# Deformable convolution on one core: the gather loop of GpSimd without its pauses

### What does this kernel compute?

```python
# _L0_conv_ref: offsets and masks by a 3x3 convolution to 27 channels
om = conv(x, w_offset) + b_offset
dy, dx, mask = om[:, 0:18:2], om[:, 1:18:2], sigmoid(om[:, 18:])
py, px = dy + row + ky - 1, dx + column + kx - 1
cols = bilinear_gather(x, py, px) * mask       # 9 taps, 4 corners each
out = einsum('bckhw,ock->bohw', cols, w_conv) + b_conv
return relu(batch_norm(out))

# the whole
x = x + _L0_conv_ref(_gn(x), ...)
x = x + _L1_conv_ref(_gn(x), ...)              # plain 3x3, 128 -> 128
```

### What does the change do?

GpSimd no longer waits for a landing after each third item. All gathers of an item count on the item's own semaphore, so ACT and DVE have one wait less for each third item. What is left to hold GpSimd back are the indices and the places in `g`.

```diff
-PAUSE_EVERY, PAUSE_UNIT = 3, 1
-
...
-def pauses_to(c, i):
-
-    n = first_item(c) + i + 1
-    return n // PAUSE_EVERY if n % PAUSE_EVERY == 0 and n < first_item(ALL) - 1 else 0
...
 def landed(c, i):
 
-    return 16 * sum(len(items(e)[i]) - (1 if pauses_to(e, i) else 0) for e in range(c + 1) if i < len(items(e)))
+    return 16 * sum(len(items(e)[i]) for e in range(c + 1) if i < len(items(e)))
...
-        paused = sem("paused")
...
                         pl.wait_ge(lerped, units_before(c - 1, used + 1) * LERP)
-                    for n, (k, t) in enumerate(units):
+                    for k, t in units:
                         pl.indirect_dma_start(
                             out=g[:, k, t].rearrange("p q c -> p (q c)"), out_offset=None, in_=tab_d,
                             in_offset=bass.IndirectOffsetOnAxis(ap=idx[:, c % 2, t, k:k + 1], axis=0),
-                        ).then_inc(paused if n == PAUSE_UNIT and pauses_to(c, i) else gathered[i], 16)
-                    if pauses_to(c, i):
-                        pl.wait_ge(paused, 16 * pauses_to(c, i))
+                        ).then_inc(gathered[i], 16)
...
             def scale_item(c, i):
                 s = first_item(c) + i
                 act.wait_ge(gathered[i], landed(c, i))
-                if pauses_to(c, i):
-                    act.wait_ge(paused, 16 * pauses_to(c, i))
...
                 dve.wait_ge(gathered[i], landed(c, i))
-                if pauses_to(c, i):
-                    dve.wait_ge(paused, 16 * pauses_to(c, i))
```

### What does the profiler show before the change?

How to read it: one execution, slowest core, us unless ns; L and a number is a source line. 1 busy time by engine, 2 the same in 40 slices (tenths; PEclk the granted TensorE clock), 3 DMA queues, 4 the chain that set the end, 5 groups by cost and what they waited for, 6 DMA issues and landing times.

```text
span 1213.3 us, 10642 instructions
## 1 busy us (share of the span) xinstructions
PE 735.9 (61%) x2380; PEld 352.3 (29%) x2380; DVE 681.2 (56%) x2662; ACT 372.5 (31%) x1026; POOL 668.1 (55%) x731
## 2 busy tenths in 40 slices
PE   6545666456555645655736735756546545557999
PEld 4221222122212212222212312322222212236776
DVE  3454656536546746555746645655545555755764
ACT  3221323423313423323323323332322332434230
POOL 4566465565565556556556556556556556254552
PEclk9775686678687777676766767777767768666999
DMA  7556464465464555455446446456446446260111
GB/s 283 156 164 189 135 192 143 142 182 155 141 192 143 173 157 165 147 156 177 144 147 183 139 146 189 142 146 191 140 144 190 141 142 192 80 176 1 49 49 59
DMA packets 55971, 181.50 MB, mean 150 GB/s; under 512 B 10980, under 2 KB 11492, under 8 KB 55524
## 3 DMA queue, kind: packets, MB, share of 16 engines
q0 software_dynamic: 51840, 169.91, 47.7%
q1 hardware_dynamic: 3780, 10.32, 2.3%
q10 hardware_dynamic: 288, 0.59, 0.1%
HBM read 176.06 MB, written 4.72 MB: 149 GB/s over the span
## 4 chain that ended last, share of the span: by engine, by line
another core or an unknown queue 30%; PE 28%; issue 15%; DVE 13%; ACT 11%; DMA 2%; POOL 1%; ACTq 0%; DVEq 0%; SPq 0%; POOLq 0%
DVE PA L841 8%; ACT PA L617 7%; PE CO L452 6%; PE TP L463 6%; PE OMT L412 6%; DVE acc L841 3%; ACT cols L596 3%; PE TP L535 2%; PE PA L535 2%; PE CO L535 2%; PE CO L438 1%; DMA g<-corner_table,idx 1%; PE OMT L535 1%; PE VU L535 1%
## 5 line engine op out<-in xcount | busy, mean ns | idle before, releaser
L357 POOL DMA_INDIRECT g<-corner_table,idx x648 | 612.7, 946 | 471.7 <-issue 331.9
L841 DVE SCALAR_TENSOR_TENSOR PA<-g,wt,PA 128x128 f32<-128x128 f32 x1296 | 357.9, 349 | 397.2 <-ACT PA L617 253.1
L463 PE MATMUL TP<-ident,acc 128*128 128x128 f32 x648 | 150.5, 354 | 444.9 <-DVE PA L841 211.6
L463 PEld LDWEIGHTS TP<-ident,acc 128*128 128x128 f32 x648 | 86.6, 174 | 592.1 <-DVE PA L841 258.4
L452 PE MATMUL CO<-cols,wcs 128*128 128x384 f32 (+1 forms) x504 | 242.1, 586 | 12.4 <-ACT cols L596 9.3
L617 ACT ACTIVATE PA<-g,wt 128x128 f32<-128x128 f32 x648 | 203.4, 353 | 122.7 <-DVE acc L841 65.4
L412 PE MATMUL OMT<-xn,woff 128*27 128x384 f32 (+2 forms) x450 | 212.3, 587 | 2.6 <-DVE wt L797 1.4
L841 DVE SCALAR_TENSOR_TENSOR acc<-g,wt,PA 128x128 f32<-128x128 f32 x648 | 188.1, 341 | 21.2 <-DVE acc L841 12.0
L596 ACT ACTIVATE cols<-TP 128x384 f32<-128x384 f32 (+1 forms) x217 | 102.0, 470 | 116.2 <-remote 67.9
L452 PEld LDWEIGHTS CO<-cols,wcs 128*128 128x128 f32 x504 | 100.4, 256 | 38.4 <-issue 26.8
L588 ACT ACTIVATE vt<-VU 9x384 f32<-9x384 f32 x24 | 11.5, 479 | 265.7 <-remote 244.5
(11 more groups left out here) (125 smaller groups left out, 509.9 us busy)
## 6 DMA issues: line engine op xcount, KB each, us to landing
g<-corner_table,idx POOLq DMA_INDIRECT x648
out_dram<-x SPq DMA_DIRECT2D x16, 288.0 KB, 2.1
x<-x_dram SPq DMA_DIRECT2D x3, 1152.0 KB, 8.2
wconv<-wconv_dram SPq DMA_DIRECT2D x1, 576.0 KB, 5.3
w<-w_dram SPq DMA_DIRECT2D x1, 576.0 KB
x<-x_dram ACTq DMA_DIRECT2D x1, 384.0 KB, 5.0
x<-x_dram SPq DMA_DIRECT2D x1, 384.0 KB, 4.7
x<-x_dram ACTq DMA_DIRECT2D x1, 192.0 KB, 3.5
```

Of the source, the lines that this page charges most:

```text
L357: pl.indirect_dma_start(out=g[:, k, t].rearrange("p q c -> p (q c)"), out_offset=None, in_=tab_d, in_offset=bass.IndirectOffsetOnAxis(ap=i ...
L463: last = nc.tensor.transpose(TP[s % 2][:, n * P:(n + 1) * P], acc[:, s % SUMS, n, :], ident[:])
L841: nc.vector.scalar_tensor_tensor(acc[:, s % SUMS, n, :] if q == 3 else a, g[:, k, t, q, :], wt[:, c % 2, q, t, k:k + 1], a, ALU.mult, ALU. ...
```

### How long did it take before?

| | |
|---|---|
| time, median of 3 runs | 1217.37 us (1204.52 to 1218.81) |
| profiled execution, own time | 1215.02 us |
| its span | 1213.3 us |
| PE busy | 735.9 us (61%) |
| DVE busy | 681.2 us (56%) |
| POOL (GpSimd) busy | 668.1 us (55%) |
| ACT busy | 372.5 us (31%) |
| queue of the gathers | 51840 packets, 169.91 MB, 47.7% of 16 engines' span |
| chain of waits, largest shares | another core or an unknown queue 30%, PE 28%, issue 15%, DVE 13%, ACT 11% |
| gathers (L357) | x648, 946 ns each, from 16.2 us to 1086.7 us |

### Did it help?

The edit cost 4.8% of the run time.

| | before | after |
|---|---|---|
| median of 10 runs | 1216.62 us (1200.16 to 1222.25) | 1270.85 us (1261.76 to 1280.69) |
| ratio | | 1.048, 95% interval 1.043 to 1.054 |
| span of the profiled execution | 1213.3 us | 1274.1 us |

Without the pauses the kernel is slower: by 54 us between the medians, and by 4.8% in the ratio, which sets the undisturbed runs of each kernel against each other and leaves out those of a slower state of the chip (the quotient of the medians is 1.045).

What follows compares the result with a forecast made beforehand. Engines waiting for instruction fetches held behind unbroken gathers were to bound the kernel: 36 + 18 = 54 us a chunk instead of 45 us, up to 200 us over 22 chunks, taken as 170 us, giving 1385 us (1250 to 1470 us).

Steps and rivals of the forecast that it cites:

- what GpSimd saves reaches nobody: Gather stage: time saved on GpSimd without pauses only lengthens its wait for indices, since DVE, ACT and PE close the loop.
- 4.5 us a chunk: GpSimd in the gather stage: saving from taking out three pauses of 1.5 us each beyond the normal gap.
- a longer wait for indices: GpSimd at a chunk's start: its 9 us wait for indices made by DVE would grow by the time saved.
- the 9 us at the start of the next one: GpSimd at a chunk's start: waits 9 us for indices, which DVE makes only after item 2 of the chunk before.
- two stalls that ended beside the end of a pause: Stalls ending at 514.91 and 617.18 us, beside pause ends at 514.77 and 616.63 us, read as fetches released by drains.
- instruction fetches: Stalls of DVE, ACT and PE: claimed to be fetches that get through only when the gathers' traffic drains.
- 36 us to the end of the stall: Each chunk: a fetch asked for in the burst waits 34 us of issue and about 2 us of landing.
- 18 us of work behind it: Each chunk: work left from the stall's end to the next indices, taken from 573.63 to 591.43 us of before.
- 170 us after a discount: Whole kernel: growth over 22 full chunks, cut from up to 200 us because some fetches are met between bursts.

### Why was the prediction right on the direction and wrong on the size?

**The main cause.** The kernel got slower by 54 us (1216.62 to 1270.85 us) because the pauses had cut the runs of gathers, and in a longer run the semaphore increments of the other engines are held back for longer. Without pauses GpSimd issues 24 gathers in 30 us; the three transposes of PE that ACT waits for ended at 921.42 us, and ACT could go on only at 939.73 us, 4.4 us after the run's end. The idle time of ACT before that copy rose from 265.7 to 412.4 us (the sum of the times by which the copy started behind its transposes from 166.4 to 249.4 us), and DVE, which sums behind ACT and makes the indices for GpSimd's next chunk, was idle before its sums for 53.9 us more, most of the 60.8 us between the two profiled executions. With the pause made longer by 1.25 us that idle time of ACT fell to 54.2 us and the kernel took 0.981 of the time of the kernel before; with each pause replaced by 2.5 us of small writes of GpSimd that wait for no landing it fell to 57.8 us and the ratio was 0.945. With half of the bytes in each gather, and no pauses, it stayed at 427.1 us.

**Right in the main: what GpSimd saves reaches nobody.** The prediction took 4.5 us a chunk off GpSimd and gave them back as a longer wait for indices. GpSimd's idle time before its gathers didn't fall but rose, from 471.7 to 525.5 us. The form was another: the wait for indices at a chunk's start shrank, from 8.7 to 6.3 us in the median, and a second stop came, of some 8.5 us before the 25th gather in the chunks that issue 24 in one run. And 4.5 us counts one pause twice: the third of a chunk lies within the 9 us at the start of the next one (27 gathers of 1.25 us, two pauses and 9 us make the 45 us), so 3 us were to be saved outside it.

**Right, and in part by luck: the pauses let something through that the others need.** This was read from two stalls that ended beside the end of a pause. The runs with a rest, a longer pause and more pauses bear out that breaks help, but the two stalls were poor evidence: of the 21 copies of vt in the kernel before that started more than 2 us behind their transposes, 6 came in the first two gathers behind a break, and 11 behind the sixth or a later one.

**Wrong: what is let through.** The prediction said instruction fetches. In a stall of 24 us of the kernel after, no packet of an instruction queue moved, and there was none in 16 of the 19 chunks in which ACT's copy of vt started more than 2 us behind the transposes. What comes late is the increment of a semaphore by PE: the transposes ended at 1017.26 us and their increment is recorded at 1035.51 us. The Trainium skill, "TensorE: Matmul & The Clock Gate", section "The cost: per-tile semaphore tail", says that where every tile's matmul increments a semaphore the increments are written one after another, each adding 26.3 ns. By that figure one increment would cost less than a tenth of a microsecond (an estimate). The trace agrees where breaks are long enough: with a rest of 2.5 us behind each 9 gathers the copy of vt started 0.04 us behind its transposes in the median. For an increment made during a run of gathers the trace shows 18.3 us, and the measurement decides.

**Wrong: the size of a chunk.** This is the step that failed: 36 us to the end of the stall and 18 us of work behind it, 54 us a chunk instead of 45 us, up to 200 us in all and 170 us after a discount. Measured are 34.1 us (905.60 to 939.73 us) and 13.9 us (939.73 to 953.61 us), 48.0 us, and these two parts are also the medians of 22 chunks; in the kernel before they are 25.0 and 20.0 us. Over the kernel the last gather moved by 53.9 us, from 1086.7 to 1140.6 us, and 7 us more lie behind it, where the sums of the last chunk end 17.8 us after the last gather instead of 10.0 us. Two things were mis-sized:

- The run isn't 27 gathers long. GpSimd stops by itself, after 24 in the chunk above and after 18 to 24 in 21 of the 24 chunks, because the next gather writes into the place of an item that the stalled engines have not summed. The stall ends its own cause, at 34.1 us instead of 36 us.
- The 18 us behind the stall were taken from one chunk of before as if they were work. They held stalls of their own: before its copy of om ACT was idle for 128.4 us in the kernel before, 116.1 us of them with the same unnamed releaser, and for 75.0 us in the kernel after, 60.2 us of them released by PE's matmuls. Most of a second stall per chunk fell away when the first grew. Counting it on in full added 4 us to each chunk.

So the growth was 3 us in a typical chunk instead of 9 us. The mean over the 23 steps from chunk to chunk went from 44.6 to 47.0 us, 2.4 us more, which gives 56 us.

**Also wrong: what the pauses cost.** The prediction took the pauses to cost the kernel next to nothing as they were, and asked only what is lost without them. They were too short: waiting for the third gather of an item to land instead of the second made the kernel 1.9% faster, and a pause after each item, nine in a chunk, made it 4.8% slower, as GpSimd then sets the pace.

**Open.** What holds the increments back inside the chip isn't shown, nor whether it is the issue of a gather or the increments that tell of its landing: both stop in a break. Two things speak for a backlog that is worked off in order, without proving it: within one run PE's older increments came through one by one, some 5 us apart, and the last three within 0.1 us; and with each pause replaced by 16 small writes of GpSimd (0.970 of the time of the kernel before), the last of these writes and ACT's copy started within 0.2 us of each other in 16 of 24 chunks. The kernel with its small writes spread over the gathers, where the idle time before the copy was 171.1 us, doesn't decide it, as 42 breaks of 1.5 us or more remained in it. Why the kernel before takes 1162 to 1217 us on three chips is open too, so the sizes of the gains hold for their chips.

### What carries over to other kernels?

When an engine stands still and the profile can't name its releaser, look up when the instruction that it needs ended: if that was long ago, the increment came late, and what ran without a break in between is the suspect. Before giving an engine off the critical path more freedom, ask what its standing still gave the others. And don't size the work behind a stall from a stretch that has stalls of its own; take the engines' busy time there, and ask which buffer stops the engine that causes the stall.

### What did the runs show of the hardware?

- During a long run of indirect gathers, one started every 1.25 us, increments made by PE arrived up to 19.0 us late (18.2 to 19.0 us in 8 of 24 chunks), and in the chunk looked at sums of DVE that wait for DVE itself started 0.35 to 1.06 us late. There it set in behind some 10 gathers, and in the 8 chunks it ended 4.3 to 4.4 us after the last one (934.36 + 0.95 to 939.73 us), some 2 us after the last packet.
- It doesn't depend on the bytes: with 84.98 MB instead of 169.91 MB gathered, ACT's idle time before vt was 427.1 us against 412.4 us.
- A break of 2.4 to 3 us behind each 9 gathers removed it (57.8 and 54.2 us idle), and so did one of 1.6 us behind each 3 gathers (60.4 us); one of 1.7 us behind each 9 did so only in part (265.7 us).
- Small writes of GpSimd that follow a run of gathers start late as well: a rest of 16 of them took 0.7 us behind the ninth gather of a chunk and 3.1 us behind the eighteenth, and in 16 of 24 chunks its last write started 0.1 to 0.2 us ahead of ACT's copy of vt.
- More work on the engine that issues the gathers made the kernel faster: with 2592 writes of one byte per partition among the 648 gathers it took 0.937 to 0.945 of the time of the kernel with pauses.
